# Two places in a hand-written order: ScalarE's copy of V, and VectorE's first-norm statistics, in the routing phase of an attention and mixture-of-experts kernel

## The chip, the cores and the metric

One core of a Trainium2 chip runs the whole layer in one launch. The metric is the device time in microseconds (us), the median of a few executions. The profile is of one more execution. TensorE (PE) does the matmuls and the transposes, VectorE (DVE) and ScalarE (ACT) the element work, GpSimd (POOL) issues the indirect transfers, and SyncE (SP) the direct ones. Each engine takes its instructions in the order in which the program lists them, and engines wait for each other by semaphores.

## The reference

64 sequences of 64 tokens with 256 features, in float32. The layer is

```
x = x + attention(layernorm(x), context)      # 16 heads of 16, causal, K and V from a context of width 64
x = x + experts(layernorm(x))                 # 64 experts of width 64, top 8, and one shared expert

def experts(h):
    shared = silu(h @ shared_gate.T) * (h @ shared_up.T) @ shared_down.T
    shared = sigmoid(h @ shared_expert_gate.T) * shared
    probs = softmax(h @ router.T)
    top_vals, top_idx = top_k(probs, 8)
    top_vals = top_vals / sum(top_vals)
    return shared + sum over the 8 chosen e of top_vals[e] * (silu(h @ gate_e.T) * (h @ up_e.T)) @ down_e.T
```

## The kernel before

The 4096 tokens are 32 blocks of 128 (two sequences each). Three phases follow each other:

1. **Routing phase** (from the start to about 445 us). A software pipeline over the blocks: step i works on several blocks at once, each part on its own block. It does attention, the shared expert, the router's top 8, and sends each token's normalised row to its 8 places in a table in DRAM (`dispatch`), by 8 indirect transfers for a block, which POOL issues (L899).
2. **Expert phase** (to about 910 us). Tiles of 128 rows are read back from `dispatch`, run through their expert, and scattered to `results`. It starts when all scatters of phase 1 have landed.
3. **Sum phase** (to the end): each token's 8 results are weighted, added and stored.

The change is in phase 1. Its order is written out by hand: each engine has its own `step(i, n)`, called 36 times by `steps`: six steps written out, six turns of a hardware loop of four steps, six steps written out. Nothing but this list sets an engine's order, and what isn't reached waits, even if it could run. A semaphore is bumped by each producer and waited for by its consumers; the name ahead of `+ 1` says which.

TensorE's step i, in its order: transpose of the normalised block (`transpose_xh`, L431, waits for `sm_ready`, the subtraction of the row maxima of block i-1, since scores and this transpose share PSUM banks); `transpose_h2` (L527) and `transpose_attn` (L510); K (L438) and Q (L456) projections; shared expert's first layer and router in one product, `shared_and_router(i - 3)` (L534); output projection (L518); `transpose_hs` (L556); `transpose_p(i - 1)` (L491), the transposes of the softmax numerators, in two halves: the first half goes to PSUM bank 5, the second half to bank 4, where V lies, so it waits for `v_ready`; `shared_down` (L562); `scores(i)` (L469, L476), which ends with `s_made`; `times_v(i - 1)` (L503); `prefix` (L548, L549); `project_v(i)` (L447).

ScalarE's step i: copies of the transposes (L710, L765, L733), the exponentials of block i-1 (L799), copy of K (L716), `gates(i - 3)` (L700, L702, L704: Exp, Ln, Exp on the 65 gate columns, the first of which waits for L534's product), copy of Q (L738), `copy_v(i - 1)` (L725, four small copies, which end with `v_ready`), copy of the shared hidden (L751), the two copies of the transposed numerators (L759), and small work (L743 to L794, L785, L771 to L777).

VectorE's step i: `place(i - 4)` (L1066 to L1074, which ends with `pos_ready`, on which POOL's 8 scatters wait), `route(i - 3)` (L994 to L1010: top 8 of the router's logits, their mask and indices; the first waits for `eg_ready`, the first instruction of ScalarE's gates), `add_attention(i - 2)` (L1025), `stats_2(i - 2)` (L1031, L1034), `shared_hidden(i - 3)` (L1017, L1020), `stats_1(i + 2)` (L961, L964: mean and variance of a block two steps ahead, which wait for the load of its x and for `xh_ready` of block i), `add_shared(i - 4)` (L1086), `normalise_2(i - 2)` (L1080), `row_max(i)` (L969, waits for `s_made`), `subtract_max(i)` (L975, ends with `sm_ready`), `divide(i - 1)` (L983, L986).

So there is a loop through the engines: L431, TensorE's products up to L534, ScalarE's L700, VectorE's list from L994 to L975, and L431 of the next step.

Of the kernel before, what the change touches and what calls it, by code (L numbers as in the profile page):

```python
# [68 lines left out]
def build(nc, x, ctxT, wq, wk, wv, wo, w8, sd, wgu, wd, consts, out):  # L69
# [5 lines left out]
    with ExitStack() as es:  # L75
# [202 lines left out]
        def apart(eng):  # L278


            if eng not in passed:
                passed[eng] = sem(f"passed{len(passed)}")
            eng.sem_inc(passed[eng], 1)
# [5 lines left out]
        def there(i):  # L289

            return not isinstance(i, int) or 0 <= i < NB
# [26 lines left out]
        def block_count(i, s):  # L318

            return (i - s) * 8 + 16  # L320
# [368 lines left out]
        def _(act):  # L689
# [5 lines left out]
            def gates(i):  # L695

                if there(i):
                    act.wait_ge(g8_made, i + 1)
                    act.wait_ge(hs_ready, i)
                    act.activation(eg, g8_ps[:, 0:I + 1], ACT.Exp, scale=-1.0).then_inc(eg_ready, 1)  # L700
                    act.wait_ge(eg_ready, i + 1)
                    act.activation(eg, eg, ACT.Ln, bias=one).then_inc(egl_ready, 1)  # L702
                    act.wait_ge(egl_ready, i + 1)
                    act.activation(eg, eg, ACT.Exp, scale=-1.0).then_inc(egs_ready, 1)  # L704

            def copy_xhT(i):
                if there(i):
                    act.wait_ge(xhT_made, i + 1)
                    act.wait_ge(q_made, i)
                    act.copy(xhT[:, :, :], xT_ps).then_inc(xhT_ready, 1)  # L710

            def copy_k(i):
                if there(i):
                    act.wait_ge(k_made, i + 1)
                    act.wait_ge(s_made, i)
                    act.copy(kM[:, :, :], k_ps).then_inc(k_ready, 1)  # L716

            def copy_v(i):
                if there(i):
                    act.wait_ge(v_made, i + 1)  # L720
                    act.wait_ge(pv_made, i)
                    for a in range(2):
                        half_ = slice(a * SEQ, (a + 1) * SEQ)
                        for b in range(2):
                            t = act.copy(VBD[half_, b, :, a * HD:(a + 1) * HD],  # L725
                                         v_ps[half_, b, :].rearrange("p (h d) -> p h d", h=HP))
                    t.then_inc(v_ready, 1)

            def copy_attnT(i):
                if there(i):  # L730
                    act.wait_ge(attnT_made, i + 1)
                    act.wait_ge(wo_made, i)
                    act.copy(attnT[:, :, :], aT_ps).then_inc(attnT_ready, 1)  # L733

            def copy_q(i):
                if there(i):
                    act.wait_ge(q_made, i + 1)
                    act.copy(qT[:, :, :], q_ps).then_inc(q_ready, 1)  # L738
# [8 lines left out]
            def copy_hsT(i):  # L747
                if there(i):
                    act.wait_ge(hsT_made, i + 1)
                    act.wait_ge(sd_made, i)  # L750
                    act.copy(hsT, hsT_ps).then_inc(hsT_ready, 1)  # L751

            def copy_p(i):
                if there(i):
                    for h in range(2):
                        act.wait_ge(pt_made, i * 2 + 1 + h)
                        if h == 0:
                            act.wait_ge(pv_made, i)
                        act.copy(PT[:, 4 * h:4 * h + 4, :], PT_ps[h]).then_inc(pt_ready, 1)  # L759

            def copy_h2T(i):
                if there(i):
                    act.wait_ge(h2T_made, i + 1)
                    act.wait_ge(g8_made, i)
                    act.copy(h2T[:, :, :], h2T_ps).then_inc(h2T_ready, 1)  # L765
# [30 lines left out]
            def exponentials(i):  # L796
                if there(i):
                    act.wait_ge(sm_ready, i + 1)
                    act.activation(SM[:, :, :, :], SM[:, :, :, :], ACT.Exp, scale=SCORE_SCALE).then_inc(p_ready, 1)  # L799

            def step(i, n):
                copy_xhT(i)
                copy_h2T(i - 3)
                copy_attnT(i - 2)
                exponentials(i - 1)
                copy_k(i)
                gates(i - 3)
                copy_q(i)
                copy_v(i - 1)
                copy_hsT(i - 4)  # L810
                copy_p(i - 1)
                keep_top(i - 3)
                rstd_2(i - 2)
                normalise_1(i + 1, (n + 1) % 2)
                rstd_1(i + 2, n % 2)
# [112 lines left out]
        def _(dve):  # L928
# [25 lines left out]
            def stats_1(i, s):  # L954
                if there(i):
                    dve.wait_ge(x_in[s], block_count(i, s))
                    dve.wait_ge(var1_ready, i)
                    if not (isinstance(i, int) and i < 2):
                        dve.wait_ge(xh_ready, i - 1)
                    apart(dve)  # L960
                    dve.bn_stats(st1, X[:, i, :]).then_inc(stats1_done, 1)  # L961
                    dve.wait_ge(stats1_done, i + 1)
                    apart(dve)
                    dve.bn_aggr(mv1[:, s, :], st1).then_inc(var1_ready, 1)  # L964
# [24 lines left out]
            def route(i, r):  # L989
                if there(i):  # L990
                    dve.wait_ge(eg_ready, i + 1)
                    dve.wait_ge(top_kept, i)
                    apart(dve)
                    dve.max(top, lg_ps).then_inc(top_ready, 1)  # L994
                    dve.wait_ge(top_ready, i + 1)
                    apart(dve)
                    dve.match_replace(rep, top, lg_ps, REMOVED).then_inc(rep_ready, 1)
                    dve.wait_ge(rep_ready, i + 1)
                    dve.wait_ge(pre_made, i)
                    dve.scalar_tensor_tensor(maskb[:, :], rep, REMOVED, signb[:, :], ALU.is_equal,  # L1000
                                             ALU.mult).then_inc(mask_ready, 1)
                    dve.max_index(idx, top, lg_ps).then_inc(idx_ready, 1)
                    if isinstance(i, int) and i == 0:
                        dve.tensor_copy(rows16[:, r, TOKEN:TOKEN + 1], places[:, :]).then_inc(token_ready, 1)
                    else:
                        dve.wait_ge(token_ready, i)
                        dve.tensor_scalar(rows16[:, r, TOKEN:TOKEN + 1], rows16[:, (r - 1) % NR, TOKEN:TOKEN + 1],
                                          float(P * TOPK), None, ALU.add).then_inc(token_ready, 1)
                    dve.wait_ge(idx_ready, i + 1)
                    dve.tensor_copy(rows8[:, r, LIST:LIST + TOPK], idx).then_inc(list_ready, 1)  # L1010
# [48 lines left out]
            def place(i, r):  # L1059

                if there(i):
                    dve.wait_ge(pre_made, i + 1)
                    if isinstance(i, int) and i == NB - 1:
                        place_spilling(i)
                    else:
                        dve.tensor_tensor(pose, pre_ps, regionrow[:, :], ALU.add).then_inc(pose_ready, 1)  # L1066
                    dve.tensor_tensor(msum[:, :], msum[:, :], maskb[:, :], ALU.add).then_inc(msum_ready, 1)
                    dve.wait_ge(pose_ready, i + 1)
                    dve.scalar_tensor_tensor(mpose, rep, REMOVED, pose, ALU.is_equal, ALU.mult).then_inc(mpose_ready, 1)
                    dve.wait_ge(mpose_ready, i + 1)  # L1070
                    apart(dve)
                    dve.max(posf, mpose).then_inc(posf_ready, 1)
                    dve.wait_ge(posf_ready, i + 1)
                    dve.tensor_copy(posi[:, r, :], posf).then_inc(pos_ready, 1)  # L1074
# [12 lines left out]

            def step(i, n):
                place(i - 4, n)
                route(i - 3, (n + 1) % NR)  # L1090
                add_attention(i - 2)
                stats_2(i - 2)
                shared_hidden(i - 3)
                stats_1(i + 2, n % 2)
                add_shared(i - 4)
                normalise_2(i - 2, (n + 2) % NR)
                row_max(i)
                subtract_max(i)
                divide(i - 1)
                if isinstance(i, int) and i == NB + 2:  # L1100
                    find_candidates()
# [194 lines left out]
```

## Time and profile before

| | |
|---|---|
| time, median of 3 runs | 984.88 us (981.75 to 987.62) |
| the profiled execution | 987.06 us, its span 985.0 us |
| TensorE busy (matmul) | 852.8 us, 87% |
| VectorE busy | 537.0 us, 55% |
| ScalarE busy | 450.4 us, 46% |
| GpSimd busy | 565.1 us, 57% |
| mean granted TensorE clock | 0.929 |
| chain that ended last, by engine | PE 59%, DVE 20%, issue 7%, DMA 6%, POOL 5% |

A row of the timeline has the start in us, the time of the instruction (or of a merged group) in us, the engine, the line, the operation, output<-input, shape and count, and in brackets the idle time before it and what ended it. A merged group's time runs from its first start to its last end, and on one engine a row can begin a little before the row above has ended, as the engine is pipelined. PEclk is the share of its full clock that TensorE was granted.

### The profile page before, as it was taken

To read this page: it belongs to the slowest core of one execution; us is meant where nothing else is said; L and a number is where in the kernel's file an instruction comes from. 1 tells how busy PE (TensorE), PEld (TensorE's weight loads), DVE (VectorE), ACT (ScalarE), POOL (GpSimd) and SP (SyncE) were. 2 spreads that over 40 slices of the span, in tenths; PEclk is the share of its full clock that TensorE was granted. 3 is DMA by queue.
4 is the path that set the end of the run, shared out by engine and by line. 5 is a ranking of instruction groups with operands and counts; after the bars stand their busy time and mean duration, and the time that the engine had idled before them with its cause. 6 is when DMAs were issued, how large, how long until landed. Compare 5 with 4: busy or idle time off the path is not lost.

```text
span 985.0 us, 25765 instructions
## 1 busy us (share of the span) xinstructions
PE 852.8 (87%) x6957; PEld 705.5 (72%) x6958; DVE 537.0 (55%) x1838; ACT 450.4 (46%) x1411; POOL 565.1 (57%) x582
## 2 busy tenths in 40 slices
PE   4988888988888898826999999999999999945786
PEld 3777777777777777505888888888888888834564
DVE  2465666565656556653445445544455445524777
ACT  3665666666656556400443344334433443341442
POOL 0056566666565646770777777777777777770000
PEclk9998999898989889757999999999999999976989
DMA  5356676663222222224666666666666446529997
GB/s 140 101 171 191 179 193 183 191 180 105 94 97 93 98 73 93 103 92 119 190 210 193 206 200 205 197 207 201 207 200 197 101 138 200 189 100 380 420 422 314
DMA packets 98660, 176.63 MB, mean 179 GB/s; under 512 B 18496, under 2 KB 75200, under 8 KB 92992
## 3 DMA queue, kind: packets, MB, share of 16 engines
q1 hardware_dynamic: 66368, 100.57, 33.5%
q0 software_dynamic: 27648, 71.42, 20.9%
q10 hardware_dynamic: 4608, 4.20, 1.2%
q8 instruction: 18, 0.29, 0.1%
q14 instruction: 18, 0.15, 0.0%
HBM read 95.11 MB, written 85.45 MB: 183 GB/s over the span
## 4 chain that ended last, share of the span: by engine, by line
PE 59%; DVE 20%; issue 7%; DMA 6%; POOL 5%; ACT 1%; DVEq 1%; SPq 1%; POOLq 0%; ACTq 0%
PE ps L657 15%; PE ps L633 14%; PE ps L619 8%; PE ps L456 5%; PE ps L438 4%; POOL dispatch L899 4%; DMA WGU<-results 4%; DVE SM L975 4%; DVE small L969 4%; PE ps L646 3%; PE ps L676 3%; PE ps L534 2%; DVE X L1224 2%; PE ps L431 1%; DVE small L1031 1%
## 5 line engine op out<-in xcount | busy, mean ns | idle before, releaser
L917 POOL DMA_INDIRECT results<-H,attnT x320 | 315.5, 986 | 126.2 <-issue 87.6
L899 POOL DMA_INDIRECT dispatch<-H,small x256 | 249.0, 973 | 193.7 <-issue 140.6
L1164 DVE COPY PT<-ps 128x512 f32<-128x512 f32 x160 | 110.6, 691 | 97.3 <-PE ps L633 84.5
L657 PE MATMUL ps<-WD,SM 64*128 x640 | 161.1, 393 | 1.6 <-ACT H L846 1.6
L633 PE MATMUL ps<-WGU,PT 128*128 x1280 | 156.9, 276 | 1.1 <-DVE SM L1196 0.8
L633 PEld LDWEIGHTS ps<-WGU,PT 128*128 128x128 f32 x1280 | 149.8, 193 | 2.0 <-issue 1.7
L657 PEld LDWEIGHTS ps<-WD,SM 64*128 64x128 f32 x640 | 114.5, 188 | 31.6 <-issue 17.5
L838 ACT COPY SM<-ps 64x256 f32<-64x256 f32 x160 | 58.6, 366 | 170.0 <-PE ps L657 169.2
L619 PE MATMUL ps<-ident,wide 128*128 128x128 f32 x640 | 90.2, 284 | 24.7 <-DMA wide<-dispatch 21.8
L619 PEld LDWEIGHTS ps<-ident,wide 128*128 128x128 f32 x640 | 69.6, 143 | 52.7 <-issue 47.0
L1196 DVE TENSOR_TENSOR SM<-SM,ps 128x128 f32<-128x128 f32 x160 | 46.0, 287 | 109.6 <-ACT SM L831 80.0
L846 ACT COPY H<-ps 128x512 f32<-128x512 f32 x160 | 94.1, 588 | 4.3 <-PE ps L657 2.4
L831 ACT ACTIVATE SM<-ps 128x128 f32<-128x128 f32 x160 | 44.3, 277 | 106.8 <-PE ps L633 97.0
L1224 DVE SCALAR_TENSOR_TENSOR X<-WGU,weight,X 128x256 f32 x128 | 61.9, 484 | 36.2 <-DMA WGU<-results 19.2
L994 DVE MAX8 small<-ps 128x8 f32<-128x64 f32 x32 | 7.5, 234 | 106.2 <-ACT small L700 106.2
L676 PE MATMUL ps<-WGU,PT 128*128 128x256 f32 x128 | 37.1, 454 | 32.2 <-DMA WGU<-results 24.0
L503 PEld LDWEIGHTS ps<-wide,PT 128*64 128x64 f32 x1024 | 56.1, 139 | 5.8 <-issue 5.3
L503 PE MATMUL ps<-wide,PT 128*64 128x34 f32 x1024 | 59.8, 227 | 0.1
L676 PEld LDWEIGHTS ps<-WGU,PT 128*128 128x128 f32 x128 | 28.9, 231 | 40.7 <-issue 35.6
L491 PE MATMUL ps<-ident,SM 128*128 128x128 f32 x256 | 40.4, 282 | 16.9 <-ACT wide L725 16.8
L710 ACT COPY wide<-ps 128x256 f32<-128x256 f32 x32 | 11.9, 372 | 87.7 <-PE ps L431 82.4
L491 PEld LDWEIGHTS ps<-ident,SM 128*128 128x128 f32 x256 | 29.2, 143 | 27.7 <-ACT wide L725 24.2
(170 smaller groups left out, 1350.2 us busy)
## 6 DMA issues: line engine op xcount, KB each, us to landing
wide<-dispatch SPq DMA_DIRECT2D x320, 129.2 KB
WGU<-results SPq DMA_DIRECT2D x32, 1024.0 KB, 15.0
WGU<-in_wgu_dram SPq DMA_DIRECT2D x8, 1024.0 KB
dispatch<-padding SPq DMA_DIRECT2D x41, 129.2 KB
results<-H,attnT POOLq DMA_INDIRECT x320
X<-in_x_dram SPq DMA_DIRECT2D x32, 128.0 KB
WD<-in_wd_dram SPq DMA_DIRECT2D x8, 512.0 KB
dispatch<-H,small POOLq DMA_INDIRECT x256
```

What stands on the lines that cost most here:

```text
L491: t = pe.transpose(PT_ps[h][:, j, :], SM[:, r, 2 * c:2 * c + 2, :], ident[:, :])
L503: t = pe.matmul(pv_ps[seq, hp, :], PT[:, t_, seq], VBD[:, b, hp, :], start=True, stop=True)
L619: n = pe.transpose(ps[:, v, (t * KC + c) * P:(t * KC + c + 1) * P], xt[:, (u + v) % NP, t, c * P:(c + 1) * P], ident[:, :])
L633: n = pe.matmul(ps[:, 2 + v, t * 2 * I:(t + 1) * 2 * I], xTs[:, v, t, kc, :], WGU[:, e, kc, :], start=(kc == 0), stop=(kc == KC - 1))
L657: n = pe.matmul(ps[:, 6 + v, t * D:(t + 1) * D], hTs[:, v, t, :], WD[0:I, expert(u + v, t), :], start=True, stop=True)
L676: t = pe.matmul(ps[:, 2 + u // 2 % 2, 0:D], diagonal[u // 2 % 2][:, k, :], res[:, u, k, :], start=(k == 0), stop=(k == TOPK - 1))
L838: act.copy(hTs[:, u % 2, :, :], ps[0:I, 4 + u % 2, 0:2 * P].rearrange("p (t r) -> p t r", t=2)).then_inc(hT_ready, 1)
L846: act.copy(eo[:, u % NP, :, :], ps[:, 6 + u % 2, :].rearrange("p (t c) -> p t c", t=2)).then_inc(eo_ready, 1)
L899: pool.indirect_dma_start(dispatch, bass.IndirectOffsetOnAxis(posi[:, r, k:k + 1], 0), rows16[:, r, 0:HALVES], None).then_inc(dispatched[r ...
L917: pool.indirect_dma_start(results, bass.IndirectOffsetOnAxis(result_at[:, u, t:t + 1], 0), eo[:, u % NP, t, :], None, bounds_check=TOKENS ...
L1164: dve.tensor_copy(xTs[:, u % 2, :, :, :], ps[:, u % 2, :].rearrange("p (t k r) -> p t k r", t=2, k=KC)).then_inc(xT_ready, 1)
L1224: t = dve.scalar_tensor_tensor(X[:, j * 2 + u, :], res[:, u, k, :], weight[:, j * 2 + u, k:k + 1], X[:, j * 2 + u, :], ALU.mult, ALU.add)
```

## The change

`copy_v(i - 1)` moves up in ScalarE's step, from behind `copy_q` to ahead of `gates`; `stats_1(i + 2)` moves up in VectorE's step, from behind `shared_hidden` to ahead of `route`. Nothing is added or taken away; every wait and every semaphore stays with its instruction. TensorE's, POOL's and SP's lists are the same.

```
                 copy_k(i)
+                copy_v(i - 1)
                 gates(i - 3)
                 copy_q(i)
-                copy_v(i - 1)
                 copy_hsT(i - 4)
...
                 place(i - 4, n)
+                stats_1(i + 2, n % 2)
                 route(i - 3, (n + 1) % NR)
                 add_attention(i - 2)
                 stats_2(i - 2)
                 shared_hidden(i - 3)
-                stats_1(i + 2, n % 2)
                 add_shared(i - 4)
```

ScalarE, one step of the pipeline, from the copy of K (L716) on; before:

```order
L716 COPY wide<-ps 128x512
L700 ACTIVATE small<-ps 128x65
L702 ACTIVATE small<-small 128x65
L704 ACTIVATE small<-small 128x65
L738 COPY wide<-ps 128x256
L725 COPY wide<-ps 64x8x16 x4
L751 COPY WD<-ps 64x128
L759 COPY PT<-ps 128x512 x2
```

ScalarE, the same step after the change:

```order
L716 COPY wide<-ps 128x512
L725 COPY wide<-ps 64x8x16 x4
L700 ACTIVATE small<-ps 128x65
L702 ACTIVATE small<-small 128x65
L704 ACTIVATE small<-small 128x65
L738 COPY wide<-ps 128x256
L751 COPY WD<-ps 64x128
L759 COPY PT<-ps 128x512 x2
```

The four copies of V (L725) went past the three gate instructions and the copy of Q (L738).

VectorE, the end of the same step, from the shared hidden's last product (L1020) to the row maxima (L969); before:

```order
L1020 TENSOR_TENSOR small<-small,ps 128x64
L961 BN_STATS small<-X 128x6
L964 BN_AGGR small<-small 128x2
L1086 TENSOR_TENSOR X<-X,ps 128x256
L1080 TENSOR_SCALAR H<-X,small 128x256
L969 TENSOR_REDUCE small<-ps 128x16
```

VectorE, two pieces of a step after the change, the start of the routing and the same end:

```order
L1074 CAST small<-small 128x8
L961 BN_STATS small<-X 128x6
L964 BN_AGGR small<-small 128x2
L994 MAX small<-ps 128x8
...
L1020 TENSOR_TENSOR small<-small,ps 128x64
L1086 TENSOR_TENSOR X<-X,ps 128x256
L1080 TENSOR_SCALAR H<-X,small 128x256
L969 TENSOR_REDUCE small<-ps 128x16
```

The two statistics instructions went from between L1020 and L1086 to between L1074 and L994, past the whole of the routing, L1025, the second norm's statistics and the shared hidden.

## Rows read from the trace of the kernel before

**Rows 1.** The waits of TensorE, 60 to 400 us: us in total, times, longest us

```profile
PE ps L431 <- DVE SM L975: 21.5, 27, 1.6
PE ps L491 <- ACT wide L725: 14.3, 25, 0.6
```

**Rows 2.** The timeline of TensorE, one step and the start of the next

```profile
210.65 0.41 PE L431 MATMUL ps<-ident,wide 128*128 128x128 f32 x2 [0.75 <-DVE SM L975]
...
213.63 0.82 PE L534 MATMUL ps<-WE,h2T 128*128 128x193 f32 x4
...
215.27 0.60 PE L491 MATMUL ps<-ident,SM 128*128 128x128 f32 x4
...
216.46 0.66 PE L491 MATMUL ps<-ident,SM 128*128 128x128 f32 x4 [0.60 <-ACT wide L725]
...
218.22 0.72 PE L476 MATMUL ps<-wide 32*64 32x128 f32 x32
...
220.81 0.65 PE L447 MATMUL ps<-WD 64*64 64x128 f32 x8
...
222.13 0.41 PE L431 MATMUL ps<-ident,wide 128*128 128x128 f32 x2 [0.67 <-DVE SM L975]
```

**Rows 3.** The timeline of VectorE in the same step

```profile
211.95 0.17 DVE L1074 CAST small<-small 128x8 int32<-128x8 f32 x1
...
214.91 0.23 DVE L994 MAX8 small<-ps 128x8 f32<-128x64 f32 x1 [2.79 <-ACT small L700]
...
218.11 0.43 DVE L961 BATCH_NORM_STATS2 small<-X 128x6 f32 x1
...
218.79 0.38 DVE L1086 TENSOR_TENSOR X<-X,ps 128x256 f32 x1
...
219.42 1.22 DVE L969 TENSOR_REDUCE small<-ps 128x16 f32<-128x1024 f32 x1
...
220.76 1.22 DVE L975 TENSOR_TENSOR SM<-ps,small 128x1024 f32<-128x1024 f32 x1
```

**Rows 4.** The timeline of ScalarE in the same step

```profile
212.89 0.58 ACT L716 COPY wide<-ps 128x512 f32<-128x512 f32 x1
...
214.49 0.23 ACT L700 ACTIVATE small<-ps 128x65 f32<-128x65 f32 x1 [1.03 <-PE ps L534]
...
215.55 0.86 ACT L725 COPY wide<-ps 64x128 f32<-64x128 f32 x4
...
216.71 1.07 ACT L759 COPY PT<-ps 128x512 f32<-128x512 f32 x2
...
218.21 0.20 ACT L794 ACTIVATE small<-small 128x1 f32<-128x1 f32 x1
```

**Rows 5.** L431 on TensorE's timeline, the starts of other steps

```profile
63.91 0.41 PE L431 MATMUL ps<-ident,wide 128*128 128x128 f32 x2 [0.56 <-DVE SM L975]
...
234.04 0.56 PE L431 MATMUL ps<-ident,wide 128*128 128x128 f32 x2 [1.11 <-DVE SM L975]
...
248.50 0.41 PE L431 MATMUL ps<-ident,wide 128*128 128x128 f32 x2 [0.74 <-DVE SM L975]
...
376.41 0.41 PE L431 MATMUL ps<-ident,wide 128*128 128x128 f32 x2 [0.74 <-DVE SM L975]
387.52 0.41 PE L431 MATMUL ps<-ident,wide 128*128 128x128 f32 x2 [0.32 <-DVE SM L975]
```

**Rows 6.** The timeline of POOL: the first scatter of a block where it is marked

```profile
213.15 0.96 POOL L899 DMA_INDIRECT dispatch<-H,small  x1 [1.77 <-issue]
224.69 0.96 POOL L899 DMA_INDIRECT dispatch<-H,small  x1 [1.71 <-DVE small L1074]
...
389.20 0.96 POOL L899 DMA_INDIRECT dispatch<-H,small  x1 [0.30 <-DVE small L1074]
```

**Rows 7.** Stretches: us, busy us (instructions) of PE, PEld, DVE, ACT, POOL, then PEclk, DMA share, GB/s

```profile
60.00:400.00 340.00, 303.58 (x3297) 245.37 (x3295) 210.83 (x711) 206.19 (x676) 211.31 (x221) 0.92 0.46 137
```

**Rows 8.** The same view, 2 us within the step that began at 234.04

```profile
236.00:238.00 2.00, 2.00 (x10) 1.78 (x10) 0.00 (x0) 1.32 (x2) 1.33 (x3) 0.50 0.23 83
```

More of the change, by code:

```diff
@@ L806, in step @@
                 copy_k(i)
+                copy_v(i - 1)
                 gates(i - 3)
                 copy_q(i)
-                copy_v(i - 1)
                 copy_hsT(i - 4)
@@ L1089, in step @@
                 place(i - 4, n)
+                stats_1(i + 2, n % 2)
                 route(i - 3, (n + 1) % NR)
@@ L1093, in step @@
                 shared_hidden(i - 3)
-                stats_1(i + 2, n % 2)
                 add_shared(i - 4)
```

## The prediction

> **What bounds the kernel now.** I read the slices of the page first: TensorE is busy 8 or 9 tenths nearly everywhere in the routing phase, and no other engine is busier than 7 tenths. So TensorE is either full, or it waits for short pieces of work of the others. The view of the waits tells which. In the 340 us of the steady routing phase TensorE waits for two things only: 21.5 us in 27 waits ahead of L431, for VectorE's subtraction of the maxima, and 14.3 us in 25 waits ahead of the second half of L491, for ScalarE's copies of V [rows 1]. The change touches exactly the work that ends late in both.
>
> One step is then read on three timelines. It lasts from L431 at 210.65 to L431 at 222.13, 11.48 us [rows 2], and the same times repeat in the steps at the full clock. What is to be seen:
>
> - TensorE idles twice. The first half of L491 starts at 215.27 and shows 0.60 us; the second starts at 216.46, after the copies of V, which run from 215.55 for 0.86 us [rows 2, 4]. Then it idles 0.67 us ahead of the last L431, which waits for L975 [rows 2, 3].
> - ScalarE could have copied V earlier. Its copy of K ends at 213.47 (212.89 + 0.58). It then sits idle for 1.03 us until L534's product is there, at 214.45 (213.63 + 0.82), and starts the gates at 214.49 [rows 2, 4]. V itself was projected at the end of the step before (L447 of this one ends at 221.46, for the next [rows 2]).
> - VectorE sits idle for 2.79 us ahead of the routing (L994 at 214.91). From there it works without a gap to L969 at 219.42, although the scores were complete at 218.94 (218.22 + 0.72) [rows 2, 3]. So it is VectorE's own list, not the scores, that starts the row maxima, 0.48 us late. In that list the statistics take the place from 218.11 to 218.79, 0.68 us [rows 3].
>
> **The change, part by part.**
>
> *The copies of V on ScalarE.* Four copies, 0.86 us, ahead of the gates: 213.47 + 0.86 = 214.33, and the product for the gates is there at 214.45. They fit with 0.12 us to spare, so I cost them at nothing; their cover is the idle 1.03 us. If it were gone, the gates, and with them L994 and the whole loop, would be later by as much as is uncovered, 0.86 us a step at worst. At the clock's lower level that idle time is longer, since L534 is later, so the cover is safe there too. The gates and the copy of Q then start as before, and the copy of the shared hidden, the next in the list, starts 0.86 us sooner, or when TensorE's transpose for it is done. The second half of L491 can follow the first at 215.87 (215.27 + 0.60), 0.59 us sooner than now. TensorE's list moves with it: the scores are complete at 218.35, and L447 ends at 220.87 in place of 221.46.
>
> *The statistics on VectorE.* Two instructions, 0.68 us with their waits, into an idle 2.79 us. They wait for x, and the view of the waits shows no wait of theirs for a load now; at the new place they are asked for 5.9 us sooner (218.11 against about 212.2), and x of a block is issued more than two steps ahead. They issue no transfer. On the loop, L969 can start at 219.42 - 0.68 = 218.74. That is behind the scores' new 218.35, so VectorE's list still decides, by 0.39 us. L1080 would come at about 218.42, and it waits for ScalarE's L794, which now ends at 218.41 [rows 4]; it gets earlier, as ScalarE's L759 ahead of it moves with TensorE.
>
> *Together:* L975 and the next L431 come 0.68 us sooner: a step of 10.80 us, with TensorE idle for some 0.58 us ahead of L431 (221.45 - 220.87). What is late next is still VectorE. Bounds for a step's gain: the statistics alone, without sooner scores, give 219.42 - 218.98 = 0.4 us, as L969 would wait for the scores. The copies alone give 0, as VectorE's list would decide. More than 0.68 us can't come of it at a given clock.
>
> *How many steps.* The statistics stand behind a route and are still there in steps 3 to 29: 27 x 0.68 = 18.4 us. The last step before the drain, from 376.41 to 387.52, has no statistics and lasts 11.11 us [rows 5]; in it and in the first steps the copies alone can give up to 0.59 us each. I take 1.0 us for all of these (between 0 and 2.4). The sum is 19.4 us.
>
> *What becomes of it at the end of the phase.* POOL issues a block's scatters at 1.27 us each, 8 to a block, so 10.1 us, and is idle 1.7 us between blocks [rows 6]. From 389.20 on it is never idle, as the last steps are short, and it sets the end of the phase, through to about 445 us. But its start at 389.20 is set by VectorE's L1074 of that step, so the whole shift passes to it. The two later phases read from `dispatch` and don't change.
>
> Against the profiled execution, 987.06 us, the sum gives 967.7 us. That execution is 2.2 us over the median of the runs shown (984.88), and half of that goes with the forecast: **966.5 us**.
>
> **TensorE's clock.** Over the 340 us its mean granted clock is 0.92 [rows 7], and the mean step isn't 11.48 us: from 63.91 to 376.41 there are 25 steps in 312.5 us, 12.50 us each [rows 5]. Nine of them are slow, as the one from 234.04 to 248.50, 14.46 us, in which the granted clock is 0.50, its lower level of 1.2 GHz [rows 5, 8]. Ahead of it TensorE had idled for 1.11 us. The excess of the 25 steps over 11.48 us is 25.5 us, of which the first step in each turn of the loop takes some 0.4 us (six times, 2.5 us), so a slow step costs (25.5 - 2.5) / 9 = 2.6 us. After the change TensorE does the same work with 0.68 us less idle time in a step, which speaks against more slow steps; but they also depend on how the thin work at a step's end (L503, L447, the wait, L431) falls in time, and no row tells that. I keep nine, with three more or less: 7.7 us either way.
>
> The Trainium skill ("TensorE: Matmul & The Clock Gate", Part 1) says that the array's lower rate is the default, that activity releases it, and that for a model the ramp penalty is under 1% of a typical kernel's span. Here the rows show 23 us, 2.3%: by the page the clock could neither undo nor add half of this change's worth, by the rows it can.
>
> **The rivals.**
>
> *POOL becomes the bound.* After L1074 ends at 212.12, POOL starts the block's first scatter at 213.15, 1.03 us later; but at 389.20, kept busy until then, it started within 0.3 us of the one before [rows 3, 6]. If the 1.03 us is a cost of every block, its period is 7 x 1.27 + 0.96 + 1.03 = 10.9 us, just over the step of 10.80, and 0.1 us x 27 = 2.7 us of the gain goes. If the shorter interval also slows each scatter by the 5% that this needs, the step is 11.4 and all but 3 us goes: about 983 us. The buffers' ring of four blocks gives it slack, and the last five blocks without a gap speak against it.
>
> *The copies of V delay the gates.* If they need more than 1.03 us in their new place, or L534's product comes sooner than they end, L994 and the loop move back by it. With 0.3 us lost in each of 27 steps the time is 966.5 + 8 = 975 us. Against it: 0.86 us now.
>
> *The slow steps become fewer.* With both of TensorE's idle times shorter, four or five slow steps fewer give 966.5 - 12 = 955 us.
>
> *The slow steps become more: slower than before.* The place is the end of a step: the scores, V and the prefix come 0.59 us sooner, VectorE's subtraction 0.68 us sooner, so the thin work and the idle 0.58 us stay together at each step's end. A step of 10.80 us that costs 2.6 us more each time it falls badly must fall so in 8 steps more than now (19.4 / 2.6 = 7.5), 17 of 27, before the gain is gone. At two slow steps of three plus some, 20 in all, it is 11 x 2.6 = 29 us more: 995 us. For it: two slow steps do follow each other once now. Against: the idle time shrinks.
>
> *The change doesn't do what it says:* the two lists move as printed, and both waits that it aims at are in the rows, so I give that nothing of its own.
>
> **How the numbers follow.** Forecast 0.75; POOL as the bound 0.05; gates delayed 0.08; fewer slow steps 0.07; more slow steps 0.05. The range holds the forecast with its three slow steps either way (959 to 974) and reaches up to the delayed gates: 958 to 976 us. A measurement of this kernel can tell about 0.5% from no change, 4.9 us, so faster means under 980. Forecast, delayed gates and fewer slow steps are faster, 0.90, and a part of POOL's case, 0.01: 0.91. The rest of POOL's case is the same, and so is a tail of the slow steps: 0.05. Slower: 0.04.
>
> **What would show it.** Right: the wait of L491's second half for L725 is gone; L431 still waits for L975, some 0.6 us; full-clock steps last about 10.8 us; L961 stands ahead of L994 in its idle time, which falls to about 2.1 us; ScalarE's idle time ahead of L700 falls to about 0.1 us; L969 starts behind L1080 with no wait for L476; the first scatter of the last blocks comes some 19 us sooner; the expert phase has its length. Wrong: full-clock steps above 11.1 us (then look at what L994 and L969 wait for), a POOL without gaps from the first blocks on, or steps of 13 to 14 us in more than half of the cases.

## The result, and the profile after

The changed kernel takes **940.74 us** (median of 4, 940.54 to 944.13) against 986.25 us before (median of 4): ratio 0.9555, 95% interval 0.9511 to 0.9599. It is faster, as forecast, but by 45 us where 20 were forecast; 940.74 lies below the range. The profiled execution of the changed kernel took 944.13 us.

The page of the changed kernel, span, TensorE's busy time, and the slices of TensorE and of its granted clock:

```profile
span 942.0 us, 25765 instructions
...
PE 826.4 (88%) x6957; PEld 687.5 (73%) x6958; DVE 537.3 (57%) x1838; ACT 450.7 (48%) x1411; POOL 564.7 (60%) x582
...
PE   4999999999999996269999999999999999927676
...
PEclk9999999899989997579999999999999999967999
```

VectorE, ScalarE and POOL do the same work in the same time as before. TensorE's busy time, though, is 26 us shorter with the same instructions: it ran less at its lower level. That is the first sign of what the forecast missed. The views of the waits, TensorE, VectorE and ScalarE, 45 to 340 us (us in total, times, longest us):

```profile
PE ps L431 <- DVE SM L975: 17.1, 27, 0.7
...
DVE small L994 <- ACT small L700: 53.9, 27, 4.9
...
ACT small L700 <- PE ps L534: 10.2, 27, 1.9
```

The wait of L491 is gone, the longest wait of L431 fell from 1.6 us [rows 1] to 0.7 us, and the copies of V sit in what was ScalarE's idle time. The timeline of one step of the changed kernel, TensorE:

```profile
191.09 0.41 PE L431 MATMUL ps<-ident,wide 128*128 128x128 f32 x2 [0.65 <-DVE SM L975]
...
194.07 0.82 PE L534 MATMUL ps<-WE,h2T 128*128 128x193 f32 x4
...
195.70 1.04 PE L491 MATMUL ps<-ident,SM 128*128 128x128 f32 x8
...
197.84 0.72 PE L476 MATMUL ps<-wide 32*64 32x128 f32 x32
...
200.43 0.65 PE L447 MATMUL ps<-WD 64*64 64x128 f32 x8
...
201.73 0.41 PE L431 MATMUL ps<-ident,wide 128*128 128x128 f32 x2 [0.65 <-DVE SM L975]
```

ScalarE in the same step:

```profile
193.32 0.58 ACT L716 COPY wide<-ps 128x512 f32<-128x512 f32 x1
...
193.79 0.86 ACT L725 COPY wide<-ps 64x128 f32<-64x128 f32 x4
...
194.93 0.23 ACT L700 ACTIVATE small<-ps 128x65 f32<-128x65 f32 x1 [0.27 <-PE ps L534]
```

VectorE in the same step:

```profile
192.70 0.43 DVE L961 BATCH_NORM_STATS2 small<-X 128x6 f32 x1
...
195.33 0.23 DVE L994 MAX8 small<-ps 128x8 f32<-128x64 f32 x1 [1.87 <-ACT small L700]
...
198.22 0.22 DVE L1020 TENSOR_TENSOR small<-small,ps 128x64 f32<-128x64 f32 x1
...
198.36 0.41 DVE L1086 TENSOR_TENSOR X<-X,ps 128x256 f32 x1
...
199.01 1.22 DVE L969 TENSOR_REDUCE small<-ps 128x16 f32<-128x1024 f32 x1
```

The step lasts 10.64 us, not 10.80. L491 runs as one piece. The scores are complete at 198.56 and L969 starts at 199.01, so VectorE's list still decides. Its distance from L994 to L969 fell from 4.51 us [rows 3] to 3.68 us.

What the mean step does is seen in the starts of L431 on TensorE's timeline. The steps 5 and 31 (answering to 63.91 and 387.52 in [rows 5]), and the two slow steps' starts and ends:

```profile
60.30 0.41 PE L431 MATMUL ps<-ident,wide 128*128 128x128 f32 x2 [0.50 <-DVE SM L975]
...
166.79 0.64 PE L431 MATMUL ps<-ident,wide 128*128 128x128 f32 x2 [0.66 <-DVE SM L975]
180.45 0.41 PE L431 MATMUL ps<-ident,wide 128*128 128x128 f32 x2 [0.59 <-DVE SM L975]
...
265.72 0.59 PE L431 MATMUL ps<-ident,wide 128*128 128x128 f32 x2 [0.65 <-DVE SM L975]
279.45 0.41 PE L431 MATMUL ps<-ident,wide 128*128 128x128 f32 x2 [0.66 <-DVE SM L975]
...
343.21 0.41 PE L431 MATMUL ps<-ident,wide 128*128 128x128 f32 x2 [0.50 <-DVE SM L975]
```

There are only these two slow steps, where there were nine. The same 26 steps last 282.9 us (343.21 - 60.30) in place of 323.6. Of the 40.7 us between:

- 26 x (11.48 - 10.64) = 21.8 us are the shorter step at the full clock;
- 15.9 us are slow steps: the nine of before lasted 125.3 us, 22.0 over 9 x 11.48; the two of now last 27.4 us, 6.1 over 2 x 10.64;
- 3.0 us are the rest, nearly all the surcharge of a loop turn's first step (how much longer it lasts than the other steps), 0.4 us before, 0.9 us in the first turn, and 0.1 us now.

With 3.6 us in the first five steps (63.91 - 60.30), L431 of step 31 comes 44.3 us sooner, and 43.0 us of it arrive in the span. The expert phase kept its length (449 to 910 us before, 404 to 866 us now).

### The profile page after: what moved, and what is told of

The parts are those of the page before. It is cut to its first block, busy times and chain, and to the rows that moved or that the text cites. A ratio compares the mean times of both kernels' runs of the same rounds, so it can differ in the third digit from the quotient of the medians.

```text
span 942.0 us, 25765 instructions
## 1 busy us (share of the span) xinstructions
PE 826.4 (88%) x6957; PEld 687.5 (73%) x6958; DVE 537.3 (57%) x1838; ACT 450.7 (48%) x1411; POOL 564.7 (60%) x582
## 4 chain that ended last, share of the span: by engine, by line
PE 59%; DVE 21%; DMA 7%; issue 6%; POOL 3%; ACT 1%; SPq 1%; DVEq 1%; POOLq 0%; ACTq 0%
PE ps L657 16%; PE ps L633 15%; PE ps L619 8%; DMA WGU<-results 4%; PE ps L456 4%; PE ps L438 4%; DVE SM L975 4%; DVE small L969 4%; PE ps L646 4%; PE ps L534 2%; POOL dispatch L899 2%; DVE X L1224 2%; PE ps L676 2%; DVE small L1031 1%; PE ps L431 1%
## 5 line engine op out<-in xcount | busy, mean ns | idle before, releaser
L676 PE MATMUL ps<-WGU,PT 128*128 128x256 f32 x128 | 35.2, 436 | 32.5 <-DMA WGU<-results 26.2
L646 PE MATMUL ps<-ident,SM 128*64 128x128 f32 x320 | 48.0, 273 | 0.7 <-DVE SM L1196 0.7
L969 DVE TENSOR_REDUCE small<-ps 128x16 f32<-128x1024 f32 x32 | 38.9, 1217 | 14.8 <-PE ps L476 14.8
L710 ACT COPY wide<-ps 128x256 f32<-128x256 f32 x32 | 11.9, 373 | 71.7 <-PE ps L431 71.7
L994 DVE MAX8 small<-ps 128x8 f32<-128x64 f32 x32 | 7.5, 234 | 65.4 <-ACT small L700 65.4
```

The lines of the kernel that those rows point to most:

```text
L646: n = pe.transpose(ps[0:I, 4 + v, t * P:(t + 1) * P], hid[:, v, t, :], ident[:, :])
L676: t = pe.matmul(ps[:, 2 + u // 2 % 2, 0:D], diagonal[u // 2 % 2][:, k, :], res[:, u, k, :], start=(k == 0), stop=(k == TOPK - 1))
L969: dve.tensor_reduce(mx.rearrange("p (r a) -> p r a", r=4), S_ps, AX.X, ALU.max).then_inc(mx_ready, 1)
```

## The experiments

All times are medians, and each ratio is against the kernel before on the same chip. Stretches at the lower clock are counted in the one profiled execution of each kernel, from 50 us to the last L431; the changed kernel has two, the kernel before nine.

**Each edit alone.** The statistics only:

```
                 place(i - 4, n)
+                stats_1(i + 2, n % 2)
                 route(i - 3, (n + 1) % NR)
...
                 shared_hidden(i - 3)
-                stats_1(i + 2, n % 2)
```

> Only the statistics move; the copies of V stay behind the copy of Q. Theory A (a slow step follows where TensorE's work at the end of a step is thin and its wait for VectorE long; the longer wait of each loop turn's first step is what made most of them): full-clock steps of about 11.0 us, since L969 now waits for the scores, TensorE's 0.6 us wait inside L491 stays, the surcharge of the loop's first step falls to 0.1 us or so, and slow steps fall from 9 to 1 to 3: about 960 us. Theory B (the two edits only shorten the path, and slow steps are as frequent as before in every order): the step's gain of 0.45 us x 27 alone, 12 us, with 8 or 9 slow steps: about 974 us.

Measured: 952.95 us, ratio 0.967 (0.962 to 0.973). In the profile the steps last 11.15 us and none is slow. TensorE's waits from 66 to 340 us, and the windows of the same stretch (us, busy us of PE, PEld, DVE, ACT, POOL, PEclk, DMA share, GB/s):

```profile
PE ps L491 <- ACT wide L725: 14.9, 25, 0.6
PE ps L431 <- DVE SM L975: 8.4, 24, 0.5
```

```profile
66.00:340.00 274.00, 250.72 (x2941) 199.81 (x2939) 192.72 (x641) 185.37 (x620) 189.01 (x197) 1.00 0.52 155
```

TensorE still waits in the middle of every step, but the granted clock is 1.00 throughout. Seven tenths of the change's gain come from this edit alone, although its step is only 0.33 us shorter. It came out 7 us below theory A's 960 us, as no slow step was left where one to three were expected. The copies only:

```
                 copy_k(i)
+                copy_v(i - 1)
                 gates(i - 3)
                 copy_q(i)
-                copy_v(i - 1)
```

> Only the copies of V move; the statistics stay ahead of L1086. Both theories: full-clock steps stay at 11.5 us, as VectorE's list decides when L969 starts; TensorE waits 1.2 us ahead of L431 in place of 0.6 + 0.7 us in two places. Theory A: that one longer wait, right behind the thin work, makes more slow steps, 15 to 20 in place of 9: slower than before, 1000 to 1015 us. Theory B: no change, 984 to 988 us.

Measured: 1012.6 us, ratio 1.027 (1.021 to 1.033): **slower**. Theory B is out. TensorE's waits and the windows of the same stretch, and one step's end on TensorE's timeline:

```profile
PE ps L431 <- DVE SM L975: 28.7, 20, 1.7
```

```profile
66.00:340.00 274.00, 244.59 (x2405) 205.03 (x2405) 153.89 (x523) 159.91 (x511) 157.50 (x164) 0.83 0.46 138
```

```profile
221.82 0.66 PE L447 MATMUL ps<-WD 64*64 64x128 f32 x8
224.05 0.41 PE L431 MATMUL ps<-ident,wide 128*128 128x128 f32 x2 [1.57 <-DVE SM L975]
```

The wait inside L491 is gone, and with it TensorE reaches the end of the step 0.6 us sooner; but VectorE is not ready sooner, so the two waits have become one, of 1.2 to 1.7 us in 18 of the 20 steps, right behind the thin work. The clock falls to its lower level in 22 stretches where the kernel before had nine, and only 20 steps fit in the 274 us. The few steps at the full clock still last 11.5 us, so no path got longer. The edit takes away the wait in the middle of the step, and costs 28 us.

**Work added inside a wait.** To shorten the wait ahead of L431 without moving anything, the V projection is done twice, which adds 0.44 us of matmuls (L447 takes 1.09 us in place of 0.65):

```
-                    for b in range(2):
+                    for b in range(4):
+                        b = b % 2
                         for a in range(2):
                             t = pe.matmul(v_ps[a * SEQ:(a + 1) * SEQ, b, :], CTX[:, s, b * SEQ:(b + 1) * SEQ],
```

> The kernel before with one part added: the V projection (L447) is computed twice with the same result, some 0.5 us more TensorE work at the end of each step, in what is now TensorE's wait for VectorE. Theory A: the wait is filled, no path gets longer, full-clock steps stay at 11.5 us, slow steps fall to 1 to 3: 970 to 975 us, faster although work was added. Theory B: 986 us, or slower.

Measured: 968.97 us, ratio 0.983 (0.978 to 0.989), 16 us faster with more work. Its steps at the full clock last 11.5 us as before, the surcharge of each turn is still there, and no step is slow: its windows row has a clock of 1.00.

```profile
66.00:340.00 274.00, 250.59 (x3008) 201.69 (x3008) 181.28 (x617) 179.47 (x595) 182.45 (x190) 1.00 0.51 151
```

So this is the price of the nine slow steps by themselves: 16 us by the medians, and 21.6 us between the two profiled executions (987.06 and 965.48), as the steps had it (22.0). The profiled one is the fastest of its four; the others may have slow steps, and weren't profiled. The counterpart puts as much work into the other wait, in the middle of the step: the first half of L491 is done twice.

```
-                        for j in range(4):
+                        for j in range(8 if h == 0 else 4):
+                            j = j % 4
```

> The kernel before with the first half of L491 (four transposes) done twice with the same result, 0.45 us more TensorE work, this time inside the 0.6 us wait for the copies of V in the middle of the step; the wait ahead of L431 stays at 0.7 us and 1.1 us. Theory A (it is the wait right behind the thin work at the step's end that counts, not TensorE's work in the step): 6 to 10 slow steps as before, 978 to 990 us. Theory D (any 0.5 us of TensorE work that fills a wait does it): 1 to 3 slow steps, 970 us as with V projected twice.

Measured: 983.63 us, ratio 0.996 (0.993 to 1.000). TensorE's waits and windows of the same stretch:

```profile
PE ps L431 <- DVE SM L976: 18.6, 23, 1.6
PE ps L492 <- ACT wide L726: 2.9, 18, 0.2
```

```profile
66.00:340.00 274.00, 252.64 (x2716) 206.06 (x2717) 170.54 (x580) 168.94 (x554) 169.50 (x176) 0.93 0.49 145
```

The wait inside L491 (L492 here) is filled, 2.9 us of it are left, and the clock stays at 0.93 with nine stretches at the lower level. Theory D is out: it matters where TensorE waits.

**The first step of each turn.** In the kernel before, the statistics move only in those six steps:

```
+                first = not isinstance(i, int) and n == 2
                 place(i - 4, n)
+                if first:
+                    stats_1(i + 2, n % 2)
...
-                stats_1(i + 2, n % 2)
+                if not first:
+                    stats_1(i + 2, n % 2)
```

> The kernel before, with the statistics moved ahead of the routing only in the first step of each of the six loop turns. Path alone: those six steps gain about 0.5 us each and lose their surcharge of 0.4 us, so 5 to 6 us: 980 us (theory B). Theory A: the longest waits ahead of L431 (1.1 us) were these steps' and are gone, so slow steps fall from 9 to 1 to 4 as well: 962 to 970 us.

Measured: 968.56 us, ratio 0.985 (0.978 to 0.992; single runs 962 to 976). Those six steps last 11.1 to 11.3 us in place of 11.9 (12.4 in the first turn), 5 us together. The profiled execution, the fastest of the four, has one slow step; by the medians 11 us are gained beyond the path, half of what nine slow steps cost. The reverse, on the changed kernel: a write of an unused tile (`idle_tile`, 128x384) in the six steps.

```
+            def idle(i, n):
+                if not isinstance(i, int) and n == 2:
+                    dve.wait_ge(idled, i - 2)
+                    dve.memset(idle_tile[:, :], 0.0).then_inc(idled, 4)
...
                 normalise_2(i - 2, (n + 2) % NR)
+                idle(i, n)
                 row_max(i)
```

> The changed kernel with one write of a tile that nothing reads (128x384) on VectorE ahead of L969, only in the first step of each of the six loop turns: some 0.4 to 0.5 us each, 3 us of path in all. Theory A (slow steps follow a long wait of TensorE behind the thin work at a step's end): those six steps wait 1.1 us again, and 4 to 7 slow steps come back in place of 2: 952 to 960 us. Theory C (slow steps depend on the length of the step and on luck, not on these waits): 944 us.

Measured: 954.77 us, ratio 0.973 (0.967 to 0.978), 14 us over the changed kernel. The six steps last 11.08 us, 0.35 us more each, 2.1 us of path; the other 12 us are slow steps, of which this profile has six.

**A delay in every step, with and without a filled wait.** The same write in each step of the changed kernel:

> The changed kernel with the same write on VectorE ahead of L969 in every step, 0.4 to 0.5 us of path in each of 32: 14 us of path. Full-clock steps of 11.1 us with a wait of 1.1 us ahead of L431. Theory A: 12 to 18 slow steps: 975 to 995 us. Theory C: steps of 11.15 us had no slow one with the statistics alone moved, so 2 slow ones and the path alone: 955 us.

Measured: 985.08 us, ratio 0.999 (0.995 to 1.003; single runs 976 to 990). And with V projected twice as well:

> As the kernel before this one (the write on VectorE in every step of the changed kernel), and the V projection computed twice, 0.5 us of TensorE work inside the wait that the write makes. Theory A: the same steps of 11.1 us, at most 3 slow ones: 952 to 960 us, 20 to 35 us less than without the second projection. Theory C: as without it, within 3 us.

Measured: 948.94 us, ratio 0.964 (0.959 to 0.969), below the 952 to 960 us of theory A. The starts of steps on TensorE's timeline, first of the one with the delay alone, then of the one with V twice (L433 is L431 here):

```profile
202.01 0.66 PE L433 MATMUL ps<-ident,wide 128*128 128x128 f32 x2 [0.80 <-DVE SM L977]
...
216.03 0.41 PE L433 MATMUL ps<-ident,wide 128*128 128x128 f32 x2 [1.00 <-DVE SM L977]
...
227.01 0.41 PE L433 MATMUL ps<-ident,wide 128*128 128x128 f32 x2 [1.00 <-DVE SM L977]
```

```profile
193.95 0.41 PE L433 MATMUL ps<-ident,wide 128*128 128x128 f32 x2 [0.57 <-DVE SM L978]
...
204.94 0.41 PE L433 MATMUL ps<-ident,wide 128*128 128x128 f32 x2 [0.57 <-DVE SM L978]
```

Both have the same full-clock step, 10.98 us (216.03 to 227.01) and 10.99 us (193.95 to 204.94), which the delay made 0.35 us longer. With a wait of 1.0 us ahead of L433 there are 17 stretches at the lower level; with 0.6 us, none. That ends theory C: the length of the step is the same in both. 0.35 us of path in 32 steps is 11 us; the changed kernel lost 44 us by it, and 36 of these came back when the wait was filled.

**Does it help the changed kernel?** V twice in the changed kernel:

> The changed kernel with the V projection computed twice. Theory A: steps stay at 10.64 us, as the 0.5 us fit into the wait of 0.65 us ahead of L431, and the two slow steps left are gone: 935 us, 6 us under the changed kernel. If the second projection is on the path in some steps: 941 us or more.

Measured: 940.46 us, ratio 0.955 (0.951 to 0.959); the changed kernel has 940.74 us. The expectation of 935 us missed. Its profiled execution has steps of 10.64 us, no slow step, and the span is 938.1 us in place of 942.0. But three of the changed kernel's four runs lie within 0.25 us of each other at 940.5 to 940.8, and only the profiled one, with its two slow steps, at 944.1. It may be that the others have fewer; they weren't profiled, so that stays open. No gain was measured from filling the wait here.

## Why the prediction was wrong

**What was right: the waits and the path.** The two waits, their releasers and the slots that take the moved work were read rightly: L491's wait went to nothing; L431 still waits for L975; ScalarE's idle time ahead of L700 fell from 1.03 to 0.27 us (0.12 was worked out; the first copy of V starts at 193.79, 0.11 us before the copy of K has ended); VectorE's list, not the scores, still decides L969; the expert phase kept its length. The bounds of a step's gain held at a given clock: the statistics alone gave 0.33 us against 0.4, and the copies alone brought no shorter step. What failed is the size of four terms. Of the 44.3 us, the 26 steps gave 21.8 us where the sum had 17.7; the steps ahead of them gave 3.6 us where the sum had 1.7 left, and part of that is the clock again, which was at 0.66 from 32 to 37 us in the kernel before; the surcharge gave 3.0 and the slow steps 15.9, where the sum had nothing for either.

**First miss, a term mis-sized: "in that list the statistics take the place from 218.11 to 218.79, 0.68 us".** They take 0.84 us. The place doesn't begin where the first statistics instruction starts, but where the instruction behind L1020 could have started. In [rows 3] L961 starts at 218.11 and L1086 at 218.79; L1020 ahead of them, in the same step before the change:

```profile
217.79 0.22 DVE L1020 TENSOR_TENSOR small<-small,ps 128x64 f32<-128x64 f32 x1
```

So it is 1.00 us from L1020 to L1086. With nothing between them it is 0.14 us (198.22 to 198.36): 0.86 us by this count, 0.84 by the step. The missing 0.18 us lie ahead of L961's start, 0.32 us behind L1020's. That L961's own waits and the computing of their counts take them is likely, but not shown. Over 26 steps the difference to 0.68 is 4 us.

**Second miss, a term left standing: the surcharge of a turn's first step.** The working took its 0.4 us as unchanged. Part of it lies on L961, which stands idle for "issue". The first step of a turn on VectorE, before:

```profile
181.09 0.43 DVE L961 BATCH_NORM_STATS2 small<-X 128x6 f32 x1 [0.26 <-issue]
...
182.49 1.22 DVE L969 TENSOR_REDUCE small<-ps 128x16 f32<-128x1024 f32 x1
```

And after the change:

```profile
158.17 0.43 DVE L961 BATCH_NORM_STATS2 small<-X 128x6 f32 x1 [0.37 <-issue]
...
160.31 0.23 DVE L994 MAX8 small<-ps 128x8 f32<-128x64 f32 x1 [1.38 <-ACT small L700]
...
164.08 1.22 DVE L969 TENSOR_REDUCE small<-ps 128x16 f32<-128x1024 f32 x1
```

It now falls ahead of VectorE's wait for the gates, which is shorter by as much here (1.38 us ahead of L994, 1.87 in the step above), and costs nothing. On the path itself this is 2 to 3 us.

**Third miss, the large one: "I keep nine, with three more or less", and "no row tells that".** The slow steps fell from nine to two, 15.9 us in this profile, and the rival with four or five fewer, 0.07 of the chance, still had it too small. A row did tell: the slow step in [rows 5, 8] starts behind a wait of 1.11 us, and the working noted it and then didn't ask what the change would do to that wait. The other steps behind such a wait, in the kernel before:

```profile
87.53 0.66 PE L431 MATMUL ps<-ident,wide 128*128 128x128 f32 x2 [1.57 <-DVE SM L975]
...
137.06 0.41 PE L431 MATMUL ps<-ident,wide 128*128 128x128 f32 x2 [1.10 <-DVE SM L975]
...
185.20 0.41 PE L431 MATMUL ps<-ident,wide 128*128 128x128 f32 x2 [1.15 <-DVE SM L975]
...
285.10 0.42 PE L431 MATMUL ps<-ident,wide 128*128 128x128 f32 x2 [1.17 <-DVE SM L975]
...
336.03 0.41 PE L431 MATMUL ps<-ident,wide 128*128 128x128 f32 x2 [1.16 <-DVE SM L975]
```

All six are slow (13.1 to 14.5 us), against three of the other twenty, which start behind 0.4 to 0.8 us. All six waits end the first step of a turn and come from VectorE's list, which the change shortens there by 0.68 us and more. The experiments show the two sides: longer waits in only those six steps put 12 us of slow steps back into the changed kernel, and a shorter list in only those six took eight of the nine from the kernel before in its fastest execution, and half of their cost by the medians.

**The rival on the slower side** named the right mechanism and the right place, and it is what one half of the change does: with the copies alone, 1012.6 us. It was kept out by the other half. Giving "the copies alone give 0" as a bound was right for the path and wrong by 28 us for the time.

**POOL as the bound** is out. Its first scatters of two blocks, after the change:

```profile
292.71 0.96 POOL L899 DMA_INDIRECT dispatch<-H,small  x1 [0.93 <-DVE small L1074]
...
303.43 0.96 POOL L899 DMA_INDIRECT dispatch<-H,small  x1 [0.91 <-DVE small L1074]
```

It still waits 0.9 us between blocks, with scatters of 0.96 us as before: it follows and is not full.

**The rule that was weighed.** The Trainium skill ("TensorE: Matmul & The Clock Gate", Part 1) puts the ramp penalty under 1% of a typical kernel's span. That sentence is on the warm-up, while the slow steps here come again and again through the routing phase, so the prediction leaned on it for more than it says. The runs here have 16 us, 1.6%, in the kernel before (V projected twice), and 36 us, 3.7%, in the one with a delay in each step. The measurement decides: slow steps were 15.9 of the 44.3 us, over a third.

**What stays open** is the exact condition. A longer single wait behind L447 makes slow steps, a filled one none; but the changed kernel, with 0.65 us in nearly all its steps, had two, and the kernel before had three behind waits of 0.7 to 0.8 us. So the length of the wait isn't all of it, and no run here separates what else it is. Filling a wait also adds work to a step's end, and no run tells the two apart; the delays of VectorE do lengthen the wait with TensorE's work unchanged, and bring slow steps.

## What to carry to other kernels

Where the granted clock is under 1.00, list the slow steps and read the wait ahead of each before costing an edit: what an edit does to that one wait can be worth more than its place on the path, and of either sign. In this kernel two short waits of TensorE were not the same as one long one: don't take away a wait early in a step unless the engine that decides its end gets sooner as well. The size of a moved piece is read from the start of the instruction ahead of it to that of the one behind it, waits and counts included, and not from its own first start.

## What the runs showed of the hardware that was not expected

- 0.44 us of useless matmuls in each step made the kernel 16 us faster (968.97 us, no path shortened), and 36 us faster where the waits were longer (985.08 to 948.94 us). The same amount of TensorE work 5 us earlier in the step did next to nothing (983.63 us, nine stretches at the lower clock as before).
- Taking away the 0.6 us wait in the middle of each step, so that the one at its end grew by as much, made the kernel 28 us slower, at a granted clock of 0.83 in place of 0.93 from 66 to 340 us.
- With waits of 1.0 us at each step's end, single runs spread over 976 to 990 us; with these filled, over 947.5 to 949.2 us.
